# Edge counting, first one-hots and group bounds rearranged in a graph attention and expert kernel

**Trace summary.** One profiled execution on the slowest core, in us unless ns is written; L12 is line 12 of the kernel. 1 busy time (PEld: TensorE's weight loads), 2 busy tenths in 40 slices (PEclk: granted clock), 3 DMA queues, 4 the chain that ended last, 5 costly groups with the idle time before them and its releaser, 6 DMA issues.

```text
span 1619.8 us, 37840 instructions
## 1 busy us (share of the span) xinstructions
PE 1294.6 (80%) x8496; PEld 1055.6 (65%) x8497; DVE 988.4 (61%) x3523; ACT 716.6 (44%) x2468; POOL 1027.1 (63%) x1032
## 2 busy tenths in 40 slices
PE   5867877787778773899999999999998154599997
PEld 5756655565566552677777777777776053599996
DVE  6586666666666563777767777777777365133332
ACT  4422222222222222665656666666665044355553
POOL 2067777777777776777777777777775047244443
PEclk9976566756565655999999999999999655799999
DMA  8901111111111116889988888888886423688884
GB/s 243 331 27 47 47 46 40 40 47 45 47 46 47 46 47 173 264 273 273 278 265 261 254 256 253 254 252 254 257 251 189 152 98 111 188 211 207 211 210 104
DMA packets 206353, 269.07 MB, mean 166 GB/s; under 512 B 71596, under 2 KB 160540, under 8 KB 206040
## 3 DMA queue, kind: packets, MB, share of 16 engines
q0 software_dynamic: 55024, 138.30, 30.4%
q1 hardware_dynamic: 151272, 130.21, 26.8%
HBM read 194.72 MB, written 74.72 MB: 166 GB/s over the span
## 4 chain that ended last, share of the span: by engine, by line
PE 34%; POOL 24%; issue 14%; DMA 12%; DVE 10%; ACT 3%; SPq 1%; DVEq 0%; POOLq 0%; ACTq 0%
POOL sorted_edges L610 12%; POOL kv L625 11%; DMA kv<-kv_table,rec 7%; PE bank L1686 6%; PE bank L1695 6%; PE bank L1591 5%; PE bank L1439 3%; DMA sorted_edges<-recb,pos 3%; PE bank L1569 3%; PE bank L1566 3%; DVE same L804 3%; PE bank L1563 2%; POOL routed_rows L655 1%; DVE loB L714 1%; ACT recb L1250 1%
## 5 line engine op out<-in xcount | busy, mean ns | idle before, releaser
L625 POOL DMA_INDIRECT kv<-kv_table,rec x492 | 470.9, 957 | 156.2 <-issue 132.2
L610 POOL DMA_INDIRECT sorted_edges<-recb,pos x392 | 402.9, 1028 | 204.5 <-issue 115.8
L1591 PE MATMUL bank<-wv,ohw 128*128 128x272 f32 x984 | 248.1, 395 | 1.0 <-ACT sums L1326 1.0
L1591 PEld LDWEIGHTS bank<-wv,ohw 128*128 128x128 f32 x984 | 179.0, 192 | 33.5 <-issue 1.5
L672 POOL DMA_INDIRECT out_x<-yt,dest x57 | 89.0, 1561 | 139.4 <-DVE yt L1189 80.3
L951 DVE TENSOR_TENSOR wv<-kv,bank 128x1024 f32<-128x1024 f32 x123 | 148.9, 1210 | 0.3 <-ACT bank L1317 0.3
L1503 PEld LDWEIGHTS bank<-cnt,loBT 128*128 128x128 f32 x784 | 129.3, 258 | 9.5 <-issue 9.3
L1563 PE MATMUL bank<-Wrpe,eaT 116*128 116x256 bf16 x492 | 96.9, 279 | 46.4 <-DMA kv<-kv_table,rec 41.0
L1503 PE MATMUL bank<-cnt,loBT 128*128 128x25 f32 x784 | 133.3, 326 | 0.7 <-DVE cnt L784 0.3
L1566 PE MATMUL bank<-qw,ohT 128*128 128x256 bf16 x738 | 124.1, 277 | 0.0
L1569 PE MATMUL bank<-kv,identb 128*128 128x256 bf16 x738 | 123.4, 277 | 0.0
(11 more groups left out here) (261 smaller groups left out, 2709.3 us busy)
## 6 DMA issues: line engine op xcount, KB each, us to landing
W1t<-in_L_ffn_W SPq DMA_DIRECT2D x57, 512.0 KB, 4.0
sorted_edges<-padrec SPq DMA_DIRECT2D x41, 360.0 KB
rec<-sorted_edges SPq DMA_DIRECT2D x123, 120.0 KB
node_sums<-sums SPq DMA_DIRECT2D x123, 119.0 KB
qw<-q_table SPq DMA_DIRECT2D x123, 96.0 KB
kv<-kv_table,rec POOLq DMA_INDIRECT x492
xt<-routed_rows SPq DMA_DIRECT2D x57, 130.0 KB, 3.1
sorted_edges<-recb,pos POOLq DMA_INDIRECT x392
```

What stands on the lines that cost most here:

```text
L610: nc.gpsimd.indirect_dma_start(rec_dram, bass.IndirectOffsetOnAxis(pos[k][:, j:j + 1], 0), recb[k][:, j, :], None).then_inc(S[f"scat{k}"], 16)
L625: nc.gpsimd.indirect_dma_start(kv[k][:, j, :], None, kv_dram, bass.IndirectOffsetOnAxis(rec[k][:, j, F_T:F_T + 1].bitcast(I32), 0)).then_i ...
L1591: mm = T.matmul(bank[2][:, 0:AW], oh32[k][:, :], wv[k % 2][:, j, :, :].rearrange("p h d -> p (h d)"), start=(j == 0), stop=(j == G - 1))
```

**Old kernel.**

| what | before |
|---|---|
| time, median of 3 runs | 1621.69 us (1617.94 to 1622.43) |
| the profiled execution: its own time / span in the profile | 1621.57 us / 1619.8 us |
| busy over the span | PE 80%, DVE 61%, POOL 63%, ACT 44% |
| pass 1, first one-hot to last matmul of the count | 13.4 to 75.6 us |
| second pass of ScalarE over x for the variance (L1218) ends | 65.9 us |
| first slots known on VectorE (L738 to L740) | 78.5 us |
| DMA engines busy with the padding fill | until about 77 us |
| last scatter issued / landed | 616.9 / 618.1 us |
| VectorE ends its last work ahead of the attention | 612.1 us |
| granted TensorE clock, 20 to 80 us / 200 to 600 us | 1.00 / 0.63 |

**Reference program.**

```python
edge_index = jnp.stack([src, dst])
h = layernorm(x)
qkv = h @ Wqkv + bqkv                       # q, k: 16 heads of 8; v: 16 heads of 16
s, t = src, dst
qe = q[s] * SCALE + (edge_attr @ Wq_rpe + bq_rpe)
ke = k[t]         + (edge_attr @ Wk_rpe + bk_rpe)
compat = einsum('ehd,ehd->eh', qe, ke)
attn = segment_softmax(compat, s, n)        # softmax over the edges of one source node
x = x + segment_sum(v[t] * attn, s, n)
# mixture of experts on layernorm(x): top 2 of 8 experts, 256 -> 512 -> 256, gelu
x = x + ffn(layernorm(x))
```

**Change tried.** Pass 1 splits a node number in its low 6 bits (0 to 63) and its run of 64 nodes (0 to 49). The one-hots of both parts are now made batch by batch on VectorE (64 x 8 and 8 x 50 elements a partition), in four buffers, so that a matmul has 64 weight columns and 50 moving columns. Two float32 matmuls join even and odd runs to the 128 x 25 counts. The float copy of the sources, the 7-bit split and `hiA` come behind pass 1. The normalization's preparation, `normalize(0)` and the first low one-hots of pass 2 come ahead of the counts' use. In pass 2 the low one-hots are made edge by edge, 8 `tensor_scalar` instead of one `tensor_tensor`, with the 128 places of an edge side by side. The group bounds are made block by block inside the loop of pass 2 (two small instructions per block) with both reductions behind the loop, and the small weights are moved from behind the loop to behind the first pair. The load of x is issued earlier.

```diff
+    HALF_LO, HALF_HI, HALF_SHIFT = P // 2, 2 * NB, 6
-        before_it = sb("before_it", [P, NG, NB], BF16)
+        before_it = [sb(f"before_it{n}", [P, NG, NB], BF16) for n in range(2)]
-        loB = [sb(f"loB{n}", [EP, P, TB], BF16) for n in range(2)]
-        lo_no = sb("lo_no", [EP, P, TB], BF16)
+        hiH = [sb(f"hiH{n}", [EP, TB, HALF_HI], BF16) for n in range(4)]
+        sel = sb("sel", [HALF_LO, P])
+        loB = [sb(f"loB{n}", [EP, TB, P], BF16) for n in range(2)]
+        lo_no = sb("lo_no", [EP, HALF_LO, TB], BF16)
+        lo_seq = sb("lo_seq", [EP, P], BF16)
...
+        def counted_batches(engine, body):
+            for i in range(4):
+                body(i, i)
+            with engine.Fori(1, NBATCH // 4) as r:
+                for k in range(4):
+                    body(4 * r + k, k)
+            body(NBATCH - 1, 0)
...
+        def lo_inner(k):
+            half = slice((k // 2) * (TB // 2), (k // 2 + 1) * (TB // 2))
+            return loB[k % 2][:, half, :].rearrange("p j n -> p (j n)").rearrange("p (n j) -> p n j", j=TB)
...
@@ sync: the load of x is issued ahead of those of dst @@
+            sp.dma_start(xs[:, 0:NB - 1, :], ...).then_inc(S["in_x"], 16)
             sp.wait_ge(S["past_end"], 3)
...
-            sp.dma_start(xs[:, 0:NB - 1, :], ...).then_inc(S["in_x"], 16)
@@ vector @@
+            V.tensor_scalar(digits[0], quarters, HALF_LO - 1, None, ALU.bitwise_and).then_inc(S["chain"], 1)
+            V.tensor_scalar(digits[1], quarters, HALF_SHIFT, None, ALU.logical_shift_right).then_inc(S["chain"], 1)
...
+            def count_onehots(i, k):
+                lo, hi = (h[:, bass.ds(i * TB, TB)] for h in (half_lo, half_hi))
+                V.tensor_tensor(lo_inner(k), lo_no[:, :, :], lo.unsqueeze(1).to_broadcast([EP, HALF_LO, TB]), ALU.is_equal)
+                return V.tensor_tensor(hiH[k][:, :, :], lo_seq[:, None, 0:HALF_HI].to_broadcast([EP, TB, HALF_HI]),
+                                       hi.unsqueeze(2).to_broadcast([EP, TB, HALF_HI]), ALU.is_equal)
             def pass1(i, k):
-                ge(dve, S["hist"], i - 1)
-                onehot(i, k).then_inc(S["onehot"], 1)
-            batches(dve, pass1)
+                ge(dve, S["hist"], i - 3)
+                count_onehots(i, k).then_inc(S["onehot"], 1)
+            counted_batches(dve, pass1)
...
+            def lo_onehot(i, k):
+                ge(dve, S["loB_used"], i - 1)
+                for j in range(TB):
+                    ins = V.tensor_scalar(loB[k][:, j, :], lo_seq[:, :], b_f[:, bass.ds(i * TB + j, 1)], None, ALU.is_equal)
+                ins.then_inc(S["loB_ready"], 1)
+            normalize(0)
+            dve.wait_ge(S["hist"], NBATCH)
+            lo_onehot(0, 0)
+            V.tensor_copy(cnt[1][0:HALF_LO, 0:2, :].rearrange("p a b -> p (a b)"), bank[7][0:HALF_LO, 0:HALF_HI]).then_inc(S["full"], 1)
+            dve.wait_ge(S["hist_whole"], 1)
...
-            for n, test in enumerate((ALU.is_le, ALU.is_equal)):
-                ge(dve, S["bounds"], 2 * n)
-                V.tensor_tensor(before_it[:, :, :], slot_of, first_slot, test).then_inc(S["bounds"], 1)
-                dve.wait_ge(S["bounds"], 2 * n + 1)
-                V.tensor_reduce(node_count[:, n, :], before_it[:, :, :], AX_X, ALU.add).then_inc(S["bounds"], 1)
+            def bounds(b):
+                for n, test in enumerate((ALU.is_ge, ALU.is_equal)):
+                    V.tensor_scalar(before_it[n][:, :, bass.ds(b, 1)].rearrange("p g a -> p (g a)"), group_slot[:, :],
+                                    tot[:, bass.ds(b, 1)], None, test).then_inc(S["bounds"], 1)
+            bounds(0)
             with dve.Fori(1, NB - 1) as i:
                 pair(i)
+                bounds(i)
+            bounds(NB - 1)
             pair(NB - 1)
             third_rest(NB - 1)
+            dve.wait_ge(S["bounds"], 2 * NB)
+            for n in range(2):
+                V.tensor_reduce(node_count[:, n, :], before_it[n][:, :, :], AX_X, ALU.add).then_inc(S["bounds"], 1)
@@ tensor @@
             def histogram(i, k):
                 pe.wait_ge(S["onehot"], i + 1)
                 for j in range(TB):
-                    mm = T.matmul(bank[7][:, 0:NB], loB[k][:, :, j],
-                                  hiA[:, :, bass.ds(i * TB + j, 1)].rearrange("p n a -> p (n a)"),
+                    mm = T.matmul(bank[7][0:HALF_LO, 0:HALF_HI], lo_inner(k)[:, :, j], hiH[k][:, j, :],
...
+            T.matmul(bank[7][:, 256:256 + NB], ident[0:HALF_LO, :], runs[:, 0:HALF_HI:2], start=True, stop=False, skip_group_check=True)
+            T.matmul(bank[7][:, 256:256 + NB], sel[:, :], runs[:, 1:HALF_HI:2], start=False, stop=True,
+                     skip_group_check=True).then_inc(S["hist_whole"], 1)
...
-                    T.matmul(bank[k][:, j * NB:(j + 1) * NB], loB[k][:, :, j],
+                    T.matmul(bank[k][:, j * NB:(j + 1) * NB], loB[k][:, j, :],
```

More of the change, by code:

```diff
@@ L71, in gnn_ffn @@
     EVENS = (NBATCH + 1) // 2
-    assert 0 < LAST < EC and NBATCH == 2 * NB - 1 and N < NB * P
+    assert 0 < LAST < EC and NBATCH == 2 * NB - 1 and NBATCH % 4 == 1 and N < NB * P
     G = 4
@@ L332, in gnn_ffn @@
         late.close()
-        names = """past_end in_src in_x in_ea in_w in_small consts identb_ready a_ready lo_ready onehot hist full tot_sb base_mm chain
+        names = """past_end in_src in_x in_ea in_w in_small consts identb_ready a_ready lo_ready onehot hist hist_whole full tot_sb base_mm chain
             bounds bounds_mm windows zwide_ready cleared base_ready pad_ready pad_done lnchain normed xT_done
@@ L337, in gnn_ffn @@
             within_ready pos_chain pos_ready recb_ready scat0 scat1 rec_ready0 rec_ready1 rec_ready2 rec_ready3
-            rec_ready4 rec_ready5 rec_ready6 rec_ready7 kv_ready0 kv_ready1 kv_ready2 kv_ready3 kv_ready4 kv_ready5
-            kv_ready6 kv_ready7 place_ready away_ready oh_ready new_ready tr_oh tr_ea tr_s oh32_ready oht_copied
+            rec_ready4 rec_ready5 kv_ready0 kv_ready1 kv_ready2 kv_ready3 kv_ready4 kv_ready5
+            place_ready away_ready oh_ready new_ready tr_oh tr_ea tr_s oh32_ready oht_copied
             eat_copied pen_ready wstk padrow_ready pad_weights rowmax_ready recb_const e1_ready e2_ready eres_ready
@@ L343, in gnn_ffn @@
             mend_exp mend_summed mend_done init_ready ex_w ex_small rowc token_no den prep prep_act
-            norm_ready hnT_done xnT_ready logit_done router hit_ready counted slots slot_ready route gate_exp filled
-            zrows_ready sent0 xt_ready0 xt_ready1 xt_ready2 w1_ready0 w1_ready1 w1_ready2 tx_done xt_copied more_ready gate_ready dest_ready h_done
-            gelu_done y_done y_copied stored0 stored1 stored2 out_begun needs y_summed out_done
+            norm_ready hnT_done xnT_ready logit_done router counted slots slot_ready route gate_exp filled
+            zrows_ready sent0 xt_ready0 xt_ready1 xt_ready2 w1_ready0 w1_ready1 w1_ready2 tx_done xt_copied more_ready dest_ready h_done
+            gelu_done y_done y_copied stored0 stored1 stored2 out_begun needs y_summed
             acc_in0 acc_in1 acc_in2 acc_in3 acc_in4 rows_begun""".split()
@@ L408, in _ @@
             sp.dma_start(s_i[EP - 1:EP, 0:LAST], src[full:E].rearrange("(p c) -> p c", c=LAST)).then_inc(S["in_src"], 16)
+            sp.dma_start(xs[:, 0:NB - 1, :], x[0:(NB - 1) * P, :].rearrange("(b p) d -> p b d", p=P)).then_inc(S["in_x"], 16)
             sp.wait_ge(S["past_end"], 3)
@@ L412, in _ @@
             sp.dma_start(t_i[EP - 1:EP, 0:LAST], dst[full:E].rearrange("(p c) -> p c", c=LAST)).then_inc(S["in_ea"], 16)
-            sp.dma_start(xs[:, 0:NB - 1, :], x[0:(NB - 1) * P, :].rearrange("(b p) d -> p b d", p=P)).then_inc(S["in_x"], 16)
             sp.wait_ge(S["init_ready"], 2)
@@ L550, in _ @@
                            allow_small_or_imprecise_dtypes=True).then_inc(S["consts"], 1)
-            nc.gpsimd.iota(lo_no[:, :, :], [[1, P], [0, TB]], base=0, channel_multiplier=0,
+            nc.gpsimd.iota(lo_no[:, :, :], [[1, HALF_LO], [0, TB]], base=0, channel_multiplier=0,
+                           allow_small_or_imprecise_dtypes=True).then_inc(S["lo_ready"], 1)
+            nc.gpsimd.iota(lo_seq[:, :], [[1, P]], base=0, channel_multiplier=0,
                            allow_small_or_imprecise_dtypes=True).then_inc(S["lo_ready"], 1)
@@ L558, in _ @@
                            allow_small_or_imprecise_dtypes=True).then_inc(S["consts"], 1)
-            pool.wait_ge(S["consts"], 6)
+            nc.gpsimd.memset(sel[:, :], 0.0).then_inc(S["consts"], 1)
+            pool.wait_ge(S["consts"], 7)
+            nc.gpsimd.affine_select(out=sel[:, :], in_=sel[:, :], compare_op=ALU.not_equal, fill=1.0, base=HALF_LO,
+                                    pattern=[[-1, P]], channel_multiplier=1).then_inc(S["consts"], 1)
             nc.gpsimd.affine_select(out=ident[:, :], in_=ident[:, :], compare_op=ALU.not_equal, fill=1.0, base=0,
@@ L691, in _ @@
             dve.wait_ge(S["in_src"], 48)
```

(101 more changed lines are left out.)

**After the run.** Faster: a run takes 0.89% less time than it did.

| | before | after |
|---|---|---|
| median | 1622.06 us (1617.94 to 1622.52, 4 runs) | 1606.49 us (1603.14 to 1607.31, 4 runs) |
| ratio to before | | 0.9911, 95% interval 0.9894 to 0.9928 |
| profiled execution: time / span | 1621.57 / 1619.8 us | 1603.14 / 1601.4 us |
| VectorE busy over the span | 61% | 65% |
| counting on TensorE ends | 75.6 us | 55.3 us |

The change makes the kernel 0.9% faster. The last scatter starts 14.8 us earlier (615.88 against 601.09 us): 9.9 us were won ahead of the first scatter, 5.5 us in the first 16, and 0.6 us lost in the other 375. Behind the last scatter nothing was changed; that stretch lay between 1000.3 and 1006.6 us in all traces here, so its 3.6 us are left out of account. Of the 15 later runs of the kernel before, one took 2332.46 us and is left out of all ratios.

The account below looks back on a forecast made before the run. TensorE's counting was taken to set the pace up to 89.5 us, then GpSimd's scatters to 618 us. The sum 1621.7 - 12 - 6 - 4 gave about 1600 us, range 1586 to 1613.

Parts of the forecast that it names:

- That most of the shorter counting does not show: Front of the kernel: most of 27 us can't be had, as ScalarE's variance pass and the padding fill hold the scatters.
- The size of it, 12 us: Before the first scatter: counting ends near 46 to 50 us, first scatter near 77.5 instead of 89.5 us, -12 us.
- The group bounds, 6 us: Early pass 2: each 3.35 us comparison held up a scatter and a 1.4 us wait followed; removing this gives -6 us.
- The steady part, 4 us: Steady pass 2: the one-hot holds up a scatter once a batch; eight short instructions should hold it less, estimated -4 us.
- The strongest other way: Pass 2: three scatters held up 0.4 us where one was, 49 batches add 39 us, about 1643 us; slower got 0.06.

**Why the prediction was right, and where it was not.**

The forecast was 1600 us, 22 us faster, from three terms: 12 us ahead of the first scatter, 6 us from the group bounds, 4 us in the steady part of pass 2. The kernel took 1606.49 us, 15.6 us less by the medians (ratio 0.9911, 0.9894 to 0.9928). Direction and place were right and the time lay in the range (1586 to 1613 us); of the three terms the last came out at nothing, and the first was 2 us smaller. By the trace the last scatter starts 14.8 us earlier: 9.9 us ahead of the first scatter, 5.5 us in the first 16, and 0.6 us lost behind them.

The main cause of the gain is the shorter counting: TensorE's 392 counting matmuls end at 55.3 us instead of 75.6, and the first scatter, which opens the stretch where GpSimd sets the pace up to the attention, starts at 79.6 instead of 89.5 us. With the old counting put back alone, the kernel was at 0.9968 of before and not 0.9911, 9.2 us lost again, and the first scatter at 88.8 us. The second cause is the group bounds: with them put back alone it was at 0.9938, 4.4 us lost again by the ratios, whose intervals meet, and 6.5 us at the last scatter by the traces.

- **That most of the shorter counting does not show.** Right in the mechanism. The count ended 20.3 us earlier, and the first scatter started 9.9 us earlier. The prediction named two things that would catch the rest: ScalarE's variance pass, for which the normalization now waits ahead of the counts, and the padding fill, which the scatters overwrite. Both proved to be gates, within 1 us of each other. With the normalization put behind the counts the slots were ready at 73.0 us instead of 78.7, yet the first scatter waited until 79.2 us, by the profile for the padding. With part of the load of the edge attributes issued behind the padding, so that the padding lands earlier, it stayed at 79.65 us. With both it started at 73.5 us, and the time went to 0.9873 of before.
- **The size of it, 12 us.** It was 9.9. A batch of counting was put at 0.7 to 0.9 us and the count's end at 46 to 50 us; it took 0.96 us on TensorE and ended at 55.3. That this miss cost nothing was luck, as it was hidden behind the two gates. Halving the weight columns took a matmul from 140 to 120 ns only, with twice the moving columns, and a gap of 0.34 us behind every 16 matmuls went; the second one-hot took 0.57 us where 0.4 of 0.69 was assumed, so 0.28. What showed was in front of the first scatter: each node's first slot was known at 71.5 instead of 70 us, and the edge-by-edge one-hots, 1.3 us instead of 0.7, stand in that chain twice. With the old one-hots of pass 2 put back alone the first scatter started 1.1 us earlier.
- **The group bounds, 6 us.** Right in what they gain at the front: the first 16 scatters took 5.5 us less (22.07 instead of 27.57 us, from the first to the 17th). The two comparisons of 128 x 3075 elements had each held up a scatter, by 2.3 and 3.0 us. The reductions behind the loop cost nothing: VectorE still waited 1.73 us for the last scatter after them. Left out of the sum were the small comparisons that replace them inside the loop. With the bounds put back alone the first 16 scatters took 10.3 us more and all others 4.0 us less, so the net of 6.5 us lies near the forecast partly by luck.
- **The steady part, 4 us.** This step failed. It was argued that the one-hot in one instruction holds up a scatter once a batch and that eight short ones would hold less. They do hold none from 200 to 600 us, but the hold-ups moved: before, 13.2 us of them in that stretch, all begun under the two-operand one-hot; after, 13.5 us, all begun under other two-operand instructions of VectorE, which now meet the start of a scatter. The mean scatter went from 1014 to 1013 ns, and with the old one-hots put back alone it was 1012 ns. The small comparisons of the group bounds, which the sum had at nothing, add to this: with them out of the loop the hold-ups from the 17th scatter on sum to 13.2 us, with them to 17.3 us, and before the change to 16.5 us. So by these single traces the short one-hots alone would have given 3.3 us, near the 4 us forecast, and the small comparisons take 4.0 us away. The Trainium skill, GPSIMD Engine Reference, section Key points, says that GpSimd shares its SBUF interfaces with VectorE and contends with VectorE instructions that have two SBUF inputs or run in a 2-port performance mode. The trace agrees for those with two inputs: before and after the change, every scatter of over 1.1 us from 200 to 600 us began under one. In which mode the short one-hots ran the profile does not show. The traces also show what follows for a forecast: the prediction removed one such instruction from the sum, while several others stood in line to take its place.
- **The strongest other way**, short one-hots that each stop a scatter, for 1643 us, did not occur: of the 31 scatters that were held up not one lay under a one-hot.

How long the stretch from the 17th scatter to the last takes is settled by these hold-ups. The traces spread from 495.5 to 503.1 us, also between kernels with the same instructions there (499.4 with the change, 502.2 with the normalization behind the counts, 503.1 with the old counting). Without what its scatters take above 0.97 us each, the stretch is 482.0 to 482.3 us long in all eight traces. Between the kernels with the same instructions most of the difference lies in the scatters that begin in the first 0.3 us of one subtraction of VectorE. Some slip in within about 0.05 us of its start and take 0.97 us, the others 1.34 to 1.52 us and one 2.07: 5 of 23 slipped in with the change, one with the normalization behind the counts, none with the old counting. What stays open is what sets this phase between the two engines; it was not controlled, so differences of 4 us between single traces of that stretch are not put down to an edit on their sum alone. That the small comparisons cost something rests on the scatters begun 0.05 to 0.06 us after the start of that subtraction: 1.21 to 1.22 us each without them, 1.5 us in all but one with them.

**What to carry to other kernels.**

Before a producer is made faster, list all that its consumer waits for at that point and when each would be ready: here a gain of 20 us in the counting met two other gates at 79 us, and opening either alone moved the first scatter by 0.4 us at most, while both moved it by 6.1 us. A trace names only the last releaser; the next one behind it has to be computed or uncovered by an experiment. And where one engine's instructions hold up another's, taking away the one that is seen to do it may only let the next one do it: count all of that kind within the period, not just the one in the profile, and count those that the change itself adds to the loop.

**What the runs showed of the hardware that was not expected.**

- A scatter of GpSimd begun under a VectorE instruction with two SBUF operands is held up in most cases: 3.29 and 3.93 us instead of 0.97 under comparisons of 3.36 us, and 1.33 us in the mean under the one-hot of 0.69 us. Under a reduction of 3.36 us with one operand it took 0.97 us, and so did those that began under the 128-column `tensor_scalar` one-hots from 120 us on.
- The hold-up can reach past the two-operand instruction. Scatters begun 0.05 to 0.06 us after the start of a `tensor_tensor` of 0.42 us, which a `tensor_scalar` of 0.41 us follows, took 1.21 to 1.22 us; where two further short comparisons stood behind that `tensor_scalar`, they took 1.5 us in all but one. The cause is open.
- The weight load of a bfloat16 one-hot of 128 x 128 took 103 ns in the mean where its columns lay side by side, in the changed kernel, and 144 ns where they lay 16 bytes apart, with the old one-hots of pass 2 put back. Both rows are groups from 200 to 600 us, in this order:

```profile
L1522 PEld LDWEIGHTS bank<-hiA,loB 128*128 128x128 bf16 x288 | 29.6, 103 | 65.5 <-issue 59.1
...
L1525 PEld LDWEIGHTS bank<-hiA,loB 128*128 128x128 bf16 x280 | 36.2, 144 | 56.1 <-issue 55.8
```

TensorE was not what the loop waited for, so nothing came of it there.
